# GpSimd subtracts the high halves of a weight chunk in two pieces instead of three

**Trace summary.** One profiled execution on the slowest core, in us unless ns is written; L12 is line 12 of the kernel. 1 busy time (PEld: TensorE's weight loads), 2 busy tenths in 40 slices (PEclk: granted clock), 3 DMA queues, 4 the chain that ended last, 5 costly groups with the idle time before them and its releaser, 6 DMA issues.

```text
span 209.2 us, 4306 instructions; the slowest of 8 cores (207.6 to 209.2 us)
## 1 busy us (share of the span) xinstructions
PE 189.5 (91%) x1612; PEld 143.3 (68%) x1612; DVE 143.5 (69%) x403; ACT 114.9 (55%) x254; POOL 58.6 (28%) x87
## 2 busy tenths in 40 slices
PE   7399799999999999897999999999999999797864
PEld 2178688888876454576559888888876747356542
DVE  3479969576677497998277755545567569888552
ACT  2576939667435258898346342332346235779540
POOL 0479999999950005000000000000000001610000
PEclk9758999999999999999699999999999999999988
DMA  4999986699000000000000000000000000000000
GB/s 91 287 295 338 334 216 177 181 291 297 21 0 3 0 2 0 3 0 3 0 2 3 0 3 0 3 2 3 0 0 0 3 0 0 2 3 0 5 0 25
DMA packets 4773, 13.55 MB, mean 65 GB/s; under 512 B 656, under 2 KB 1296, under 8 KB 4624
## 3 DMA queue, kind: packets, MB, share of 16 engines
q1 hardware_dynamic: 4752, 13.27, 21.6%
HBM read 13.14 MB, written 0.13 MB: 63 GB/s over the span
## 4 chain that ended last, share of the span: by engine, by line
PE 65%; DVE 16%; ACT 8%; POOL 3%; issue 3%; DMA 3%; SPq 1%; DVEq 0%; ACTq 0%
PE pp L473 30%; PE pp L508 14%; PE pp L267 6%; POOL w_lo L1256 3%; DVE scratch L632 3%; DVE nmax L626 3%; DMA scratch<-in_wall 3%; PE pp L1208 2%; ACT scratch L675 2%; PE pp L787 2%; ACT scratch L666 2%; PE pp L905 2%; PE pp L276 1%; PE pp L732 1%; PE pp L468 1%
## 5 line engine op out<-in xcount | busy, mean ns | idle before, releaser
L473 PE MATMUL pp<-xT_hi,w_hi 128*128 128x256 bf16 x200 | 55.2, 280 | 3.1 <-ACT xT_hi L422 1.7
L473 PE MATMUL pp<-xT_hi,w_lo 128*128 128x256 bf16 x200 | 55.1, 279 | 0.0
L473 PE MATMUL pp<-xT_lo,w_hi 128*128 128x256 bf16 x200 | 54.7, 279 | 0.0
L1256 POOL TENSOR_TENSOR w_lo<-scratch,w_hi 128x256 bf16<-128x256 f32 x72 | 50.1, 733 | 9.5 <-ACT w_hi L1267 9.5
L431 ACT ACTIVATE silu<-pp 128x256 f32<-128x256 f32 x50 | 19.0, 381 | 35.9 <-PE pp L473 35.9
L322 DVE TENSOR_TENSOR QKT<-silu,pp 128x256 f32<-128x256 f32 x44 | 18.4, 419 | 22.2 <-ACT silu L431 22.0
L508 PE MATMUL pp<-w_hi,ghi 128*128 128x256 bf16 x100 | 27.2, 272 | 0.8 <-DVE glo L334 0.8
L508 PE MATMUL pp<-w_hi,glo 128*128 128x256 bf16 x100 | 27.2, 272 | 0.0
L508 PE MATMUL pp<-w_lo,ghi 128*128 128x256 bf16 x100 | 27.2, 272 | 0.0
L334 DVE TENSOR_TENSOR glo<-g,ghi 128x256 bf16<-128x256 f32 x50 | 26.4, 528 | 0.4
L1131 POOL MEMSET V<- 128x16 bf16 x1 | 0.2, 168 | 92.1 <-DVE xTf L284 92.1
(11 more groups left out here) (182 smaller groups left out, 306.6 us busy)
## 6 DMA issues: line engine op xcount, KB each, us to landing
scratch<-in_wall SPq DMA_DIRECT2D x25, 384.0 KB, 7.2
wm<-in_wmisc SPq DMA_DIRECT2D x1, 2312.0 KB, 14.8
cf<-in_const_f SPq DMA_DIRECT2D x1, 353.0 KB, 6.4
x<-in_x SPq DMA_DIRECT2D x2, 128.0 KB, 2.2
cb<-in_const_bf SPq DMA_DIRECT2D x1, 224.0 KB, 6.5
out<-x_own SPq DMA_DIRECT2D x1, 128.0 KB, 1.7
cf<-in_const_f SPq DMA_DIRECT2D x1, 72.5 KB, 3.8
gate<-in_gate SPq DMA_DIRECT2D x1, 16.0 KB, 5.3
```

The source lines that it names most:

```text
L473: return nc.tensor.matmul((h1(c), h3(c))[m], w[:, at], xs[:, k * SEQ:(k + 1) * SEQ], start=first, stop=last, skip_group_check=(c == 0))
L1256: nc.gpsimd.tensor_tensor(w_lo[:, at], tile(w_stage[c % STAGES], m), w_hi[:, at], ALU.subtract).then_inc(w_lo_done, 1)
```

**Old kernel.**

| what | before |
|---|---|
| median of 3 runs | 211.12 us (210.8 to 212.19) |
| the profiled execution | 211.04 us |
| its span in the profile, slowest core | 209.2 us |
| spans of the 8 cores | 207.6 to 209.2 us |
| TensorE matmul busy | 189.5 us (91%) |
| VectorE busy | 143.5 us (69%) |
| ScalarE busy | 114.9 us (55%) |
| GpSimd busy | 58.6 us (28%) |
| L1256, GpSimd subtraction, x72 | 50.1 us, 733 ns each |

**Reference program.**

```python
scores = jax.nn.sigmoid(xt @ gate_w.T)
original_scores = scores
sg = scores.reshape(T, N_GROUPS, E // N_GROUPS)
...
_, idx = jax.lax.top_k(masked, TOPK)
...
h1 = jnp.einsum('td,eid->tei', xt, W1)
h3 = jnp.einsum('td,eid->tei', xt, W3)
g = jax.nn.silu(h1) * h3 * combine[:, :, None]
y = jnp.einsum('tei,edi->td', g, W2)
z = jax.nn.silu(xt @ Ws1.T) * (xt @ Ws3.T) @ Ws2.T
return (y + z).reshape(shape)
```

**Modification.** For each of its 24 chunks GpSimd issues one subtraction of 512 columns (both up matrices) and one of 256 (the down matrix), in place of three of 256. The counts that other engines wait for follow: two per chunk, up(c) waits for the first, down(c) and the reload of the staging buffer for the second. The arithmetic is the same.

```diff
-        def is_split(eng, c, part=3):
+        def is_split(eng, c, part=2):
...
-                eng.wait_ge(w_lo_done, 3 * (c - (c > BY_VECTOR)) + part)
+                eng.wait_ge(w_lo_done, 2 * (c - (c > BY_VECTOR)) + part)
...
-                            pe.wait_ge(done, 1 if w is w_hi else m + 1)
+                            pe.wait_ge(done, 1)
...
             def up(c):
-                is_split(pe, c, 2)
+                is_split(pe, c, 1)
...
                 pool.wait_ge(w_hi_done, n + 1)
-                for m in range(3):
-                    at = slice(c * CW + m * D, c * CW + (m + 1) * D)
-                    nc.gpsimd.tensor_tensor(w_lo[:, at], tile(w_stage[c % STAGES], m), w_hi[:, at],
+                for a, b in ((0, 2 * D), (2 * D, CW)):
+                    at = slice(c * CW + a, c * CW + b)
+                    nc.gpsimd.tensor_tensor(w_lo[:, at], w_stage[c % STAGES][:, a:b], w_hi[:, at],
                                             ALU.subtract).then_inc(w_lo_done, 1)
```

**After the run.** Slower: a run takes 1.9% more time than it did.

| | before | after |
|---|---|---|
| median | 211.66 us (210.8 to 212.19, 4 runs) | 215.34 us (215.09 to 216.33, 4 runs) |
| spans of the 8 cores | 207.6 to 209.2 us | 211.3 to 214.5 us |
| L1256, GpSimd | x72, 50.1 us | x48, 45.0 us |
| VectorE busy | 143.5 us | 152.7 us |

The kernel became slower: the ratio is 1.019 (95% interval 1.0144 to 1.0237), about 4.0 us; the two medians differ by 3.7 us. Two of all the executions told of here ran over 20 us longer with cores of one die at a lower clock (233.4 us for the kernel before, 238.06 us for the one with added products), and the ratios leave them out. GpSimd, the engine whose work was regrouped, got 5.1 us less busy, and VectorE, whose instructions are the same, 9.2 us busier.

The account below looks back on a forecast made before the run. The prediction took VectorE's routing to bound the first MoE before up(7), and TensorE after 26 us. Delays of 3.6 and 1.2 us made 4.8, less a few tenths: +4.5 us, 215.6 us, range 213.0 to 218.0.

Parts of the forecast that it names:

- The main cause: Routing in the first MoE: VectorE enters only between two GpSimd instructions, one dependent step each; the change removes one of three openings per chunk.
- The wait before up(7): TensorE's 1.22 us stop in the first MoE: GpSimd is named, but VectorE's gated(3), ending 0.14 us earlier, was taken as bounding.
- The term that was too large: First MoE, before up(7): gated(3) and with it up(7) come 4.8 us later, from +3.6 us and some 1.2 us.
- the length of the long piece: GpSimd's subtractions during the routing: pieces of about 1.35 and 0.69 us, 2.04 us a chunk.
- The count of chunks: Routing between 18.5 and 25.1 us: some 10 steps need five chunks, 10.2 us, so +3.6 us.
- The steps from 14 to 18 us: Early routing: about five VectorE steps add some 1.2 us by the same rule of openings.
- The few tenths taken off for phases that fall better: Allowance on the 4.8 us delay: a few tenths may come off through better phases, leaving +4.5 us.
- No later slack gives it back.: First MoE after up(7): TensorE has its whole queue still to do, so no later slack recovers the 4.8 us.
- A little fixed cost of GpSimd falls away, off the path.: GpSimd's subtractions: work stays near 2.07 us a chunk; at most a small fixed cost goes, without TensorE waiting for it.
- The other side: VectorE enters during long subtractions too, or up(7) waits for GpSimd: nothing slows, 210.8 us; within 1% had 0.14.

**Why the prediction was right in its cause and its sum, and where two of its terms were off.**

**The time.** Forecast 215.6 us, measured 215.34; forecast +4.5 us, measured about +4.0 us, slower as said.

**The main cause, as forecast.** VectorE's small two-input steps of the routing pass only when GpSimd ends an instruction, and the change gives them two such ends per chunk instead of three. A 128x32 step that took 0.59 to 0.70 us now takes up to 1.19 us. gated(3), which frees the PSUM bank that up(7) needs, came 2.7 us later (14.02 instead of 11.36 us after the routing began, mean of the cores). With three pieces again for chunks 0 to 9 alone, which are split while the routing runs, the kernel took 212.02 us; with two pieces for just these chunks and three behind them it took 215.32 us; with one piece for them, 217.62 us.

**The wait before up(7) is VectorE's, not GpSimd's.** The profile names GpSimd before and after. The prediction went by the end of gated(3), 0.14 us before TensorE went on; it is 0.15 us in the changed kernel, and with products put into the pause the profile itself names VectorE. GpSimd's own part of up(7) was done 2.1 us before TensorE went on in the kernel before and 4.4 us before it in the changed one.

**The term that was too large.** The later gated(3) was priced at 4.8 us; it measured 2.7. The step that failed is the length of the long piece: 1.35 us was taken, nearly twice a short one of 0.69, and it measured 1.12 us from start to start, with 0.62 for the short one. The short piece had been taken from a mean that holds the longer gaps where a VectorE step of 256 columns comes in between (0.82 us from start to start, against 0.62 to 0.63 for most). The count of chunks was right: on the slowest core the routing's second half, up to gated(3), passed while GpSimd worked through five chunks, but these took 8.90 us (20.00 to 28.90), not 10.2. The steps from gated_low(0) to gated(3) took 9.0 us, where 6.9 stood before. The Trainium skill, "Perfetto Trace Analysis", section "GPSIMD Engine Instruction", says to time such instructions by the start-to-start spacing and not by the reported duration. The trace agrees, if by little: a long piece is reported with 1.15 or 1.16 us where the next one starts after 1.12.

The steps from 14 to 18 us were priced at 1.2 us. From the routing's start to gated_low(0) the mean of the cores went from 4.47 to 5.02 us, so 0.55 (0.85 on the slowest cores, 4.54 to 5.39): in the changed kernel's slowest core GpSimd pauses for 1.76 us before 20.00, waiting for ScalarE's high halves, and the steps pass freely in it.

**The term that was left out.** The clock. TensorE's pause grew from 0.9 to 1.7 us to 2.8 to 3.3 us, and on seven of eight cores it ran on at 1.2 GHz for all or most of the next stretch (granted clock 0.50 to 0.63 from 29 to 32 us). That costs 1.7 us between gated(3) and the transposes. With 12 idle products of 512 columns in the pause the clock stayed at 1.00 on all cores, and the kernel took 213.71 us, 1.6 us less, with gated(3) as late as ever. So the cause was right and the good sum was luck, two errors that nearly cancelled: 4.8 for 2.7, and nothing for 1.7. The few tenths taken off for phases that fall better had no row behind them either.

**"No later slack gives it back."** Right: in the profiled executions the mean span of the cores rose by 4.4 us, the sum of the two shifts, 2.66 + 1.72.

**"A little fixed cost of GpSimd falls away, off the path."** It is larger than thought, 50.1 us became 45.0, and it isn't off the path. TensorE doesn't wait for it, but a chunk that takes less time brings the openings closer together, and the routing waits for those. It is the same error as the length of the long piece, and it is why the later gated(3) cost 2.7 us and not 4.8.

**The other side.** That VectorE might get in during a long subtraction, or that up(7) waits for GpSimd, is refuted by the steps of 1.19 us, by GpSimd's part of up(7) that was long done, and by the kernels with three pieces and with one. On the port itself the Trainium skill, "SBUF — State Buffer", section "Who interferes with whom", states that a VectorE instruction with two SBUF inputs contends with a GpSimd instruction that reads SBUF, and calls the port pair that they share an exclusive lock. The traces agree: a 128x32 step took 0.17 to 0.18 us in GpSimd's pauses, 1.19 us during a long piece, 1.67 during a 768-column one, while the product with an input in PSUM kept its 0.42 us.

**What to carry to other kernels.**

While GpSimd subtracted back to back from SBUF, the length of one of its instructions set the step time of VectorE's chain of dependent two-input instructions: 0.59 to 0.70 us behind 256 columns, up to 1.19 behind 512, 1.67 behind 768. Joining instructions to save their fixed cost lengthens that step. Cut GpSimd's bulk work fine while such a chain is on the path, and coarser only when no short chain runs beside it.

When a delay opens a pause in TensorE, look at the granted clock of the stretch behind it and price both: here 2.7 us of delay brought 1.7 us of slow clock.

Where a wait has several semaphores, compare the end of each candidate with the moment at which the waiting engine goes on; the name that the profile gave to the wait before up(7) was wrong in every version but one.

**What the runs showed of the hardware that was not expected.**

- The pause alone didn't settle the clock. Core 5 of the changed kernel paused for 3.29 us like core 1 and kept 1.00, while core 7 paused for 2.75 us and fell to 0.51. With two pieces for chunks 0 to 9 alone, two cores kept 1.00 after 3.28 us. What tells them apart is open.
- A VectorE instruction with one SBUF input can be held too: a TENSOR_SCALAR of 128x2 took 0.17 us with GpSimd idle (L242 of the kernel before, at 4.25 us), and the routing's one took 1.19 us inside a 768-column piece, ending at 24.86, 0.02 us after the piece (23.19 + 1.65). The reductions and the reciprocal beside it, 0.17 to 0.19 us, never were. The Trainium skill, "SBUF — State Buffer", section "Who interferes with whom", lists `tensor_scalar` among the operations that can take the shared ports; that this instruction ran in such a mode wasn't tested.
- GpSimd's subtraction takes 0.62 us for 256 columns and 1.12 for 512, from start to start, and 1.60 for 768 (19.78 to 21.38), so 0.12 to 0.16 us of it is fixed and the rest some 1.9 ns a column.
